# Eight-core decoder kernel: one program block for the layers behind the delta rounds, norms and MLP by the tile of rows

**Profile.** The page is one execution under the profiler, slowest core; times in us unless marked ns, Lnnn a source line. Parts: engine busy times, 40 slices in busy tenths (PEclk is TensorE's granted clock), DMA queues, the critical chain, the costliest instruction groups (busy, mean ns, idle before and its releaser), DMA issues. The chain is left out here.

```text
span 808.2 us, 16363 instructions; the slowest of 8 cores (795.5 to 808.2 us)
## 1 busy us (share of the span) xinstructions
PE 685.3 (85%) x6708; PEld 525.3 (65%) x6708; DVE 440.8 (55%) x886; ACT 324.3 (40%) x731; POOL 176.0 (22%) x160
## 2 busy tenths in 40 slices
PE   0978889988988898999968799999994975767998
PEld 0857777777877786888856455566562863545666
DVE  0596878686886788333523666666641134362111
ACT  1853643255315641233214566666640103352211
POOL 1030008200640055000420333333320000331111
PEclk9979999999999999577989899999997986778999
DMA  7060020202020203121029200000003950000800
GB/s 206 13 199 2 15 94 1 108 3 107 1 107 2 95 23 122 47 94 48 1 69 326 62 1 1 1 1 1 2 0 118 327 203 1 1 1 0 277 17 6
DMA packets 11177, 54.58 MB, mean 68 GB/s; under 512 B 2592, under 2 KB 4256, under 8 KB 6880
## 3 DMA queue, kind: packets, MB, share of 16 engines
q1 hardware_dynamic: 10384, 53.11, 20.2%
q10 hardware_dynamic: 720, 0.43, 0.2%
HBM read 53.35 MB, written 0.13 MB: 66 GB/s over the span
## 5 line engine op out<-in xcount | busy, mean ns | idle before, releaser
L1540 POOL TENSOR_SCALAR mla_prob<-mla_prob,mla_rec 128x1601 f32<-128x1601 f32 x32 | 51.3, 1603 | 129.5 <-DVE mla_rec L1604 129.5
L663 PE MATMUL bank<-xnT,pool 128*128 128x256 f32 x256 | 65.1, 411 | 1.8 <-DVE dn_AT L1143 1.8
L1583 DVE TENSOR_REDUCE mla_nh<-bank 128x1 f32<-128x800 f32 x64 | 60.6, 987 | 10.9 <-PE bank L1479 10.6
L1071 POOL TENSOR_TENSOR dn_R<-dn_vp,dn_ks 128x512 f32<-128x512 f32 x8 | 10.0, 1270 | 248.5 <-DVE dn_ks L1226 248.5
L1479 PE MATMUL bank<-mla_rot,mla_q 64*128 64x400 f32 (+1 forms) x256 | 56.8, 550 | 4.3 <-ACT mla_prob L1556 2.8
L663 PEld LDWEIGHTS bank<-xnT,pool 128*128 128x128 f32 x256 | 51.1, 205 | 11.2 <-issue 2.9
L1507 PE MATMUL bank<-pool,mla_kv 128*64 128x256 f32 (+1 forms) x416 | 51.3, 386 | 2.4 <-ACT mla_cT L1571 2.4
L1556 ACT ACTIVATE mla_prob<-bank,mla_nm 128x800 f32<-128x800 f32 x32 | 29.7, 929 | 55.3 <-DVE mla_nm L1586 55.3
L916 ACT ACTIVATE pool<-bank 128x512 f32<-128x512 f32 x32 | 18.6, 592 | 80.9 <-PE bank L663 60.7
L1494 PE MATMUL bank<-ident,mla_prob 128*128 128x128 f32 x384 | 48.7, 277 | 0.4 <-DVE pool L1594 0.4
L1507 PEld LDWEIGHTS bank<-pool,mla_kv 128*64 128x64 f32 (+1 forms) x416 | 28.5, 136 | 28.5 <-issue 12.0
(11 more groups left out here) (300 smaller groups left out, 1440.1 us busy)
## 6 DMA issues: line engine op xcount, KB each, us to landing
pool<-in_m_w SPq DMA_DIRECT2D x12, 1152.0 KB, 9.1
pool<-in_dn_w SPq DMA_DIRECT2D x4, 2048.0 KB, 9.6
pool<-in_mla_tall SPq DMA_DIRECT2D x8, 704.0 KB, 4.9
moe_ring<-in_m_w SPq DMA_DIRECT2D x4, 1152.0 KB, 31.7
pool<-in_dn_wz SPq DMA_DIRECT2D x4, 1024.0 KB, 9.7
dn_wo<-in_dn_wo SPq DMA_DIRECT2D x4, 1024.0 KB, 5.6
pool<-in_mla_low SPq DMA_DIRECT2D x8, 192.0 KB, 3.6
ffn_gate<-in_f_gate SPq DMA_DIRECT2D x1, 1024.0 KB, 8.5
```

The costliest lines, as they stand in the source:

```text
L663: last = nc.tensor.matmul(m.bank[:, bank, SEQ * a:SEQ * a + SEQ], w[:, k, 2 * hf + a, HW * ch:HW * ch + HW], m.xnT[:, k, :], start=(k == 0 ...
L1540: nc.gpsimd.tensor_scalar(prob[:, u % 2, :], prob[:, u % 2, :], rec[:, u % 2:u % 2 + 1], 1.0, ALU.mult, ALU.mult).then_inc(s_pn, 1)
L1583: nc.vector.tensor_reduce(nh[:, u % 2, half:half + 1], m.bank[:, 2 * half:2 * half + 2, 0:width], mybir.AxisListType.XY, ALU.max, negate=T ...
```

**Old kernel.**

| what | value |
|---|---|
| time, median of 3 runs | 813.86 us (811.38 to 816.05) |
| the profiled execution's own time | 810.08 us |
| its span on the slowest core | 808.2 us (cores: 795.5 to 808.2) |
| granted clock, all cores | 0.911 to 0.923 |
| PE busy | 685.3 us, 85% |
| DVE, ACT, POOL busy | 440.8, 324.3, 176.0 us |
| from the last product of a layer to the first of the next, delta to latent | 415.07 to 422.07 |
| latent to MLP | 614.60 to 626.84 |
| MLP to causal attention | 649.44 to 655.59 |
| causal to context attention | 699.84 to 704.76 |
| context attention to experts | 729.36 to 734.49 |

**Computes.**

```python
x = x + delta_attention(norm(x))      # q, k, v and gates, conv of 4 taps, gated delta rule by chunks of 64, 16 key heads
x = x + latent_attention(norm(x), ctx)  # 16 heads over 1601 context rows of 64, roped
x = x + (silu(norm(x) @ Wg.T) * (norm(x) @ Wu.T)) @ Wd.T   # hidden 1024
x = x + causal_attention(norm(x))     # 16 query heads of 16, 4 key heads, rope
x = x + causal_context_attention(norm(x), ctx)  # keys and values from the context alone
x = x + experts(norm(x))              # 64 experts of width 96, the best 8, their softmax renormalised
```

**Change tried.**

- All layers behind the delta rounds stand in one block; their tiles lie in one allocation with fixed places (`Room`, `AT_...`), and each layer is a set of functions, one for each engine, called in order.
- A norm is no block of its own: each engine's steps for a tile of rows are called where the tile becomes ready. That of the latent layer is done in the delta rounds' block, the others in the layer ahead of them; the second tile's transposes stand in the layer behind.
- The last context product of the latent layer and the whole MLP go tile by tile (128 columns).
- The loads for the experts are issued in the common block; those of the latent layer's context stay ahead of the later weights, but come behind the norm.
- The context layer's keys and values are projected on TensorE between the MLP and the transposes of the fourth norm; ScalarE copies them there.
- At the start the gate logits' weights and bias go ahead of the delta weights on SyncE, which come in two parts, and the masks and the like behind them.

```diff
@@ -63,12 +64,12 @@
         def _(sp):
             sp.dma_start(m.x[:], x.rearrange("(c p) d -> p c d", p=P)).then_inc(s_load, 16)
             fetch(sp)
-            sp.wait_ge(s_load, 32)
         @block.scalar
         def _(act):
             act.dma_start(m.ident[:], ident4.rearrange("p (n q) -> p n q", n=4)).then_inc(s_load, 16)
             fetch_small(act)
+            act.wait_ge(s_load, 32)
...
+    def statistics(self, dve, t):
+        n, v, count = self.n, self.nc.vector, self.count[t]
+        v.bn_stats(n.stat[:, t, :], self.m.x[:, t, :]).then_inc(n.s_stat, 1)
+        dve.wait_ge(n.s_stat, count)
+        v.bn_aggr(n.mv[:, t, :], n.stat[:, t, :]).then_inc(n.s_mv, 1)
+        dve.wait_ge(n.s_mv, count)
+        v.tensor_scalar(n.vare[:, t:t + 1], n.mv[:, t, 1:2], 1e-5, None, ALU.add).then_inc(n.s_eps, 1)
+    def power(self, pool, t):
+        n = self.n
+        pool.wait_ge(n.s_eps, self.count[t])
+        self.nc.gpsimd.tensor_tensor(n.rstd[:, t:t + 1], n.vare[:, t:t + 1], self.m.neghalf[:, 0:1],
+                                     ALU.pow).then_inc(n.s_rstd, 1)
+    def scale(self, dve, t):
+        n = self.n
+        dve.wait_ge(n.s_rstd, self.count[t])
+        self.nc.vector.tensor_scalar(self.xn[:, t, :], self.m.x[:, t, :], n.mv[:, t, 0:1], n.rstd[:, t:t + 1],
+                                     ALU.subtract, ALU.mult).then_inc(n.s_xn, 1)
+    def turn(self, pe, t):
+        pe.wait_ge(self.n.s_xn, self.count[t])
+        for k in range(KD):
+            last = self.nc.tensor.transpose(self.m.bank[:, self.banks[t], P * k:P * k + P], self.xn[:, t, P * k:P * k + P],
+                                            self.m.ident[:, 0, :])
+        last.then_inc(self.n.s_tr, 1)
+    def copy(self, act, t):
+        act.wait_ge(self.n.s_tr, self.count[t])
+        self.nc.scalar.activation(self.m.xnT[:, :, P * t:P * t + P],
+                                  self.m.bank[:, self.banks[t], 0:KD * P].rearrange("p (k n) -> p k n", k=KD),
+                                  ACT.Copy).then_inc(self.n.s_done, 1)
+    def wait(self, eng, t):
+        eng.wait_ge(self.n.s_done, self.count[t])
...
-    def fetch(self, sp):
+    def fetch_logits(self, sp):
         s_in, d = self.s["in"], self.d
         sp.dma_start(self.w[:], d["dn_wba"]).then_inc(s_in, 16)
         sp.dma_start(self.dt[:], d["dn_dt"].partition_broadcast(P)).then_inc(s_in, 16)
-        sp.dma_start(self.alog[:], d["dn_alog"].partition_broadcast(P)).then_inc(s_in, 16)
-        sp.dma_start(self.upper[:], d["dn_upper"]).then_inc(s_in, 16)
+    def fetch_sums(self, act):
+        s_in, d = self.s["in"], self.d
+        act.dma_start(self.upper[:], d["dn_upper"]).then_inc(s_in, 16)
+        act.dma_start(self.alog[:], d["dn_alog"].partition_broadcast(P)).then_inc(s_in, 16)
...
+        def fetch_weights(sp):
+            first_gates.fetch_logits(sp)
+            sp.dma_start(w[:, :, :, 0:2 * HW], d["dn_w"][0, :, :, :, 0:2 * HW]).then_inc(s_wqk, 16)
+            sp.dma_start(cw[0][:], d["dn_cw"][0]).then_inc(s_cw[0], 16)
+            sp.dma_start(w[:, :, :, 2 * HW:QKV], d["dn_w"][0, :, :, :, 2 * HW:QKV]).then_inc(s_w, 16)
+        start(nc, m, d["x"], d["ident4"], fetch_weights, first_gates.fetch_sums)
         def fetch(sp):
+            for dst, src in ((masks, "masks"), (swap, "swap"), (nw, "nw")):
+                sp.dma_start(dst[:], d["dn_" + src]).then_inc(s_cst, 16)
             sp.dma_start(wz, d["dn_wz"][0]).then_inc(s_wz, 16)
         layer_norm(nc, m, norm, range(C), fetch)
...
-                    sp.wait_ge(vj.sem, vj.after(e - 2, LAST_CONV))
-                    sp.dma_start(cw[s][:], d["dn_cw"][e]).then_inc(s_cw[s], 16)
+                    if not first(e):
+                        sp.wait_ge(vj.sem, vj.after(e - 2, LAST_CONV))
+                        sp.dma_start(cw[s][:], d["dn_cw"][e]).then_inc(s_cw[s], 16)
...
-                    pe.wait_ge(s_w, e * 16 + 16)
+                    if not first(e):
+                        pe.wait_ge(s_w, e * 16 + 16)
                     for n, job in ((PJ.index(p), p) for p in jobs):
                         bank = take(job, e, e - 1)
                         if first(e):
+                            pe.wait_ge(s_wqk if job[1] < 2 else s_w, 16)
...
+                for t in range(C):
+                    nxt.turn(pe, t)
...
+                for t in range(C):
+                    nxt.copy(act, t)
+                nxt.wait(act, C - 1)
...
+                        if last_round(e) and n % 2:
+                            dve.wait_ge(vm.sem, vm.after(e, ("x+", n)))
+                            nxt.statistics(dve, n // 2)
+                            nxt.scale(dve, n // 2)
...
+    def sync(sp):
+        for dst, src in ((key, "ctxT"), (cosT, "cosT"), (sw, "swT"), (sinT, "sinT")):
+            for rows, at in halves:
+                sp.dma_start(dst[rows], d["mla_" + src][:, at:at + HALF]).then_inc(s_kin, 16)
+    def finished(sp):
+        sp.wait_ge(s_y, C)
...
+        def context_of_tile(t, tiles):
+            for lt in tiles:
+                k = min(P, LEN - P * lt)
+                for h in range(2):
+                    at = SEQ * h + P * t
+                    last = nc.tensor.matmul(m.bank[L * h:L * h + L, END_BANKS[t], P * t:P * t + P], kv[0:k, lt, :],
+                                            PT[0:k, (PAIRS - 1) % 2, lt, at:at + P],
+                                            start=(lt == 0), stop=(lt == LT - 1))
+            if tiles[-1] == LT - 1:
+                last.then_inc(s_pv, 1)
+        def outputs(pairs, tiles):
+            for i in pairs:
+                for t in tiles:
+                    pe.wait_ge(s_ctc, i + 1 + (t if i == PAIRS - 1 else 0))
+                    last = nc.tensor.matmul(m.bank[:, t, 0:D], cT[:, i, P * t:P * t + P], wouts[:, i, :],
+                                            start=(i == 0), stop=(i == PAIRS - 1))
+                    if i == PAIRS - 1:
+                        last.then_inc(s_y, 1)
...
+        outputs([PAIRS - 2], range(C))
+        pe.wait_ge(s_pa, 2 * PER * PAIRS)
+        pe.wait_ge(s_pd, 2 * PER * PAIRS)
+        pe.wait_ge(s_ctc, PAIRS - 1)
+        context_of_tile(0, range(LT))
+        context_of_tile(1, range(LT // 2))
+        outputs([PAIRS - 1], [0])
+        context_of_tile(1, range(LT // 2, LT))
+        outputs([PAIRS - 1], [1])
+        nxt.turn(pe, 0)
...
+        for t in range(C):
+            act.wait_ge(s_pv, PAIRS + t)
+            nc.scalar.activation(cT[:, PAIRS - 1, P * t:P * t + P], m.bank[:, END_BANKS[t], P * t:P * t + P],
+                                 ACT.Copy).then_inc(s_ctc, 1)
+        for t in range(C):
+            nxt.copy(act, t)
...
+        for t in range(C):
+            dve.wait_ge(s_y, t + 1)
+            nc.vector.tensor_tensor(m.x[:, t, :], m.bank[:, t, 0:D], m.x[:, t, :], ALU.add).then_inc(s_x, 1)
+            dve.wait_ge(s_x, t + 1)
+            nxt.statistics(dve, t)
+            nxt.scale(dve, t)
...
+    sg, hT = room.part(AT_S, 2, C, 2, P), room.part(AT_S + 4 * SEQ, 2, C, 2, P)
+    GU = [(0, 0), (1, 0), (0, 1), (1, 1), (2, 0), (2, 1), (3, 0), (3, 1)]
+    DOWN = [(0, 0), (0, 1), (1, 0), (1, 1), (2, 0), (3, 0), (2, 1), (3, 1)]
+    def sides(e, t):
+        return m.bank[:, 2 * (e % 2) + t, :].rearrange("p (side a n) -> p side a n", side=2, a=2)
+    def tensor(pe):
+        def gate_up(e, t):
+            if e >= 2:
+                pe.wait_ge(s_h, GU.index((e - 2, t)) + 1)
+            for side, weight in enumerate((w.gate, w.up)):
+                for a in range(2):
+                    for k in range(KD):
+                        last = nc.tensor.matmul(sides(e, t)[:, side, a], weight[:, 2 * e + a, k, :],
+                                                m.xnT[:, k, P * t:P * t + P], start=(k == 0), stop=(k == KD - 1))
+            last.then_inc(s_gu, 1)
+        def down(e, t):
+            pe.wait_ge(s_h, GU.index((e, t)) + 1)
+            for a in range(2):
+                last = nc.tensor.matmul(m.bank[:, 4 + t, 0:D], hT[:, e % 2, t, a, :], w.down[:, 2 * e + a, :],
+                                        start=(e == 0 and a == 0), stop=(e == STEPS - 1 and a == 1))
+            last.then_inc(s_y, 1)
+        pe.wait_ge(w.loaded, 48)
+        norm.wait(pe, 0)
+        gate_up(0, 0)
+        gate_up(1, 0)
+        norm.turn(pe, 1)
+        norm.wait(pe, 1)
+        gate_up(0, 1)
+        gate_up(1, 1)
+        down(0, 0)
+        gate_up(2, 0)
+        down(0, 1)
+        gate_up(2, 1)
+        down(1, 0)
+        gate_up(3, 0)
+        down(1, 1)
+        gate_up(3, 1)
+        down(2, 0)
+        down(3, 0)
+        down(2, 1)
+        down(3, 1)
+        keys_of.project(nc, m, pe)
+        nxt.turn(pe, 0)
+    def scalar(act):
+        for n, (e, t) in enumerate(GU):
+            act.wait_ge(s_gu, n + 1)
+            if e >= 2:
+                act.wait_ge(s_h, GU.index((e - 2, t)) + 1)
```

(227 more changed lines are left out.)

1004 lines of the change are left out of this document (453 added, 551 removed).

**Outcome.** The kernel now needs 3.3% less time.

The changed kernel takes 788.25 us (median of 4 runs, 783.95 to 790.01), the kernel before beside it 814.95 us. The ratio is 0.9668, 95% interval 0.9623 to 0.9713, so 26.7 us less. The same kernel on another chip took 788.23 us against 813.0 us, ratio 0.9711 (0.9668 to 0.9754). In some executions the cores of one die run at a lower granted clock and the time is longer; the ratios leave these executions out, the medians in us do not.

The account below looks back on a forecast made before the run. The prediction took TensorE's idle stretches between layers and while inputs arrive as what the change touches, less the narrower products' cost; terms -7, +1.5, -7.5, -5, -9.5 and -3.5 sum to -31, so about 783 us, range 771 to 797.

Parts of the forecast that it names:

- Latent layer to MLP: Between last latent product and MLP's first: 12.2 us idle, about 2 stay (-10); 128-column context product adds about 2.5; net -7.5 us.
- Keys out of the causal attention: Causal attention, last scores to first transposes: 15.07 us against 5.70 next layer; keys made within the fourth norm, -9.5 us.
- MLP to causal attention: Between MLP and causal attention: 6.15 us idle, half of it filled, and products at a better clock, -5 us.
- The last two norms: The last two norms lose their barriers, -3.5 us.
- Start: Kernel start: gate logits, with two small loads ahead of the weights, begin 6 to 8 us earlier, first round too: -7 us.
- Into the latent layer: Latent layer's start: norm saves about 1.5 us, context keys lose about 5 us head start, ScalarE's copy holds TensorE; net +1.5.
- the forecast's slower rival: Whole kernel 830 us: narrow products at half clock +26.5, logits gain nothing, late keys cost 4, against 15 saved; slower chance 0.02.

**Why the prediction was right, and where single steps were off.**

**The main cause.** The change took away idle time of TensorE behind the latent layer. From that layer's last product to the last expert product the kernel before needs 188.57 us at the median of the cores and the changed kernel 162.65, 25.9 us less, while the whole time fell by 26.7 us (814.95 to 788.25). Two places make two thirds of it: the way from the latent layer to the MLP (10.89 to 0.79 us) and that from the last scores of the causal attention to its first transposes (12.63 to 4.54 us). The forecast of 783 us was near because it priced stretches of idle time one by one, and in part by luck, since its errors went both ways: between latent layer and MLP 4.1 us more were saved than forecast, at the start, in the delta rounds, into the latent layer, into the causal attention and by the moved keys 1.3 to 3.0 us less each. It was 5 us too low because of the front half. Up to the latent layer's first scores it forecast 5.5 us less, and the medians say 1.7 us more (-5.1, +3.0, -2.5 and +6.2, with rounding); behind them it forecast 25.5 us less.

**Latent layer to MLP: -7.5 forecast, -11.6 measured.** The forecast took the wait of 7.15 us for SyncE's work: it issued the experts' loads inside the norm's block, and the block could not end before. That was tested alone: in the kernel before with only those loads moved into the MLP's block the wait fell to 1.19 us and the stretch by 4.6 us, of which the MLP gave 1.1 back, since more of its products ran in the low clock behind the norm. The other 5.5 of 10.1 us belong to the rest of the change, the norm by the tile under running products and the block ends that are gone; they were not separated. The cost set against it was too high: 2.5 us for context products of 128 columns. 104 of them take 6.12 us (4.37 and 1.75) where 52 of 256 columns took 5.83, so 0.3 us. The layer's stretch from its first scores even shrank by 1.2 us, and the MLP kept its length (22.69 and 22.39 us), as forecast.

**Keys out of the causal attention: -9.5 forecast, -7.7 measured** (-8.1 up to the transposes, +0.4 in the scores). The step was that ScalarE copies the context keys ahead of its exponentials, so that the softmax waits for products that it doesn't need. With the keys alone put back there, ScalarE's first exponential came behind products, copies and table load, the stretch from the last scores to the first transposes went from 4.54 to 11.73 us, and the kernel took 792.74 instead of 788.23 us. The norm where the keys stand now is 1.8 us shorter without them, so the move is worth 5.4 us in the stretches; the 4.5 us in the time agree, but the intervals of the two ratios overlap. The forecast took 15.07 us from a core that ran the keys' products at about half the speed, as only four of eight did, compared them with the next layer's stretch of 5.70 us, and left the norm's price to another term.

**MLP to causal attention: -5 forecast, -3.7 measured** (2.4 in the norm, 1.3 in the projections). The norm is still 3.72 us, because the keys' products fill it. **The last two norms: -3.5 forecast**; the ways into the context attention and into the experts are 1.7 and 1.8 us shorter.

**Start: -7 forecast, -5.1 measured at the first tap of the convolution (32.77 to 27.68 us).** The forecast saw the logits free of their loads. In their place the end of the norm's block held them: SyncE, which comes to it last, took 5.95 us to issue one load of 224 KB behind the two halves of the weights. The Trainium skill (Perfetto Trace Analysis, section "DMA Instruction — HWDGE (DVE, Sync)") says that the span which a profile shows for such an instruction ends once its descriptors are made, and that only then the sequencer is free for the next; this trace agrees: the issue ran from 4.90 to 10.85 us, and the next began at 10.90. With the weights in one piece the packets of the first 30 us fell from 3889 to 1952, the issue took 0.33 us and the logits began 3.7 us earlier, yet the first tap came 1.4 us later, since the whole weights landed later than the first half. So two limits lay behind each other, the block's end and the landing of the weights. Of the 5.1 us, an unknown part reaches the delta layer's end: with the old load order put back, that layer ended at 410.25 us against 407.26 and 409.58, and the times can't be told apart.

**Into the latent layer: +1.5 forecast, +3.8 measured (25.02 to 28.84 us from the delta layer's last product to the first scores). In proportion this is the step that was sized worst; the forecast's slower rival, which priced the late context keys at 4 us, came nearer.** Its mechanism was right: the norm went ahead of the block, so the context loads lost their head start, and ScalarE's copy of the roped half holds back the query copies. With this copy and the context transposes put behind all query pairs, TensorE ran its 64 products without a stop and the first scores came after 20.51 us instead of 23.65. What the forecast left out is the clock, in two places. Ahead of the wait, the norm's idle time is 2.5 us shorter, and more of the first 48 products lie in the low clock behind it: they took 13.35 us instead of 12.16 at the median, which gives back half of what the norm saved. Behind the wait, on the slowest core, eight query products took 3.78 us after 4.22 us of idle time and the last eight 3.62, where the kernel before needed 1.99 for its last eight; the mean granted clock was 0.71 from 413 to 441 us, against 0.87 from 420 to 440 us before, so the lower of its two levels (1.2 GHz of 2.4) held for more of the stretch. The Trainium skill (TensorE: Matmul & The Clock Gate, section "HAM oscillation — how this bites in real kernels") describes the same pattern, a wait for a transfer from which TensorE returns at its lower clock; here the trace agrees on six of eight cores, while on the other two, with waits of 1.26 and 2.35 us, the products behind ran at full speed.

**The rival that would have ended slower**, at 830 us, needed narrow products at half the clock, worth 26.5 us. The MLP's ran at a granted clock of 1.00 from 616 to 638.5 us.

**Open.** The delta rounds took 3.0 us more in the profile after, which the forecast put at nothing, since the change leaves their products as they are. The kernel before with only the experts' loads moved, the same up to there, took 378.9 us for this stretch instead of 376.9. From the third round's last output product to the fourth's first it took 84.7 to 101.2 us over the eight cores of one execution of the changed kernel, at a mean granted clock of 0.92 and 0.71, so the 3.0 us can be the clock's chance; the runs don't settle whether an earlier start favours it.

**What to carry to other kernels.**

Ask of every block end which engine comes to it last; where it is one that only issues transfers, move the issues and the wait is gone. An operation that only fills a gap of one engine can hold another through its program order, so look at what its consumer stands in front of. When a norm is pulled into the stage ahead, the loads that it used to hide come due: issue them as early, or put their first consumer behind the work that doesn't need them. Expect to gain less than the idle time taken away, since slow products at TensorE's lower clock can take its place, as they did here in the MLP and in the latent layer's first queries.

**What the runs showed of the hardware.**

- A wait of 4.22 us cost TensorE more than itself: 16 products behind it took 7.40 us, against 1.99 us for eight of the same at the full clock. On two of the eight cores, behind waits of 1.26 and 2.35 us, the products kept their speed.
- Part of an idle time that was taken away came back as slow products: with the wait ahead of the MLP cut to 1.19 us from 4.3 to 7.4 us, the MLP's first 16 products took 6.5 us instead of 5.4 at the median of the cores.
- Products of 128 columns on weights 64 columns wide, issued in turn for two halves of the bank, took 59 ns each (6.12 us by 104), those of 256 columns 112 ns (5.83 us by 52): splitting by tiles was nearly free.
- Loading the weights in two parts, with rows of half the length, doubled the packets (3889 against 1952 for 4.18 MB), and the issue of a load of 224 KB behind them took 5.95 us instead of 0.33.
- The same stretch of the last delta round took between 84.7 us (granted clock 0.92) and 101.2 us (0.71) on cores of one chip in one execution of the same program. The metric is the slowest core, so this spread sits on top of every difference of a few us. Most single stretches behind the latent layer agreed to 0.1 us between two profiles of the changed kernel (3.72 and 3.72 us into the causal attention, 22.39 and 22.39 for the MLP), where the ratios of the times have intervals of about 4 us to either side.
